# Projections as products of 32 output columns in four column tiles

## The chip, the cores and the metric

The kernel runs on the 8 cores of one Trainium2 chip. Each core works on one of the 8 sequences of the batch by itself, with the same program. A core has TensorE (matrix products), DVE (VectorE), ACT (ScalarE), POOL (GpSimd) and SP (SyncE), which go through their own lists of instructions and wait for each other by semaphores. The metric is the time of one execution on the device, in microseconds (us), of the slowest core.

## The reference

One layer of a transformer on `x` of 8 x 2048 x 1024, cut to what matters (`xn` is the layer norm of `x`, biases are added everywhere):

```
Q, K, V = xn @ Wq, xn @ Wk, xn @ Wv            # 16 heads of 64
scores  = Q K^T / 8 - 0.25 * log(distance), causal
x       = x + softmax(scores) V @ Wo
xn2     = layernorm(x)
W_real, W_imag = contraction of the small tensors G1, G2     # 512 x 512 each
x       = x + [xn2_r W_real^T - xn2_i W_imag^T, xn2_r W_imag^T + xn2_i W_real^T]
```

The last line is one product with a combined matrix `Wf` of 1024 x 1024. So there are five projections of 1024 to 1024: K, Q, V, O (with Wo) and F (with Wf).

## The kernel before, in words

A sequence is 16 tiles of 128 tokens, or 4 chunks of 512 queries. All products read bf16 and add up in f32 in PSUM. TensorE's work comes in three heads, each in an order of its own, and a written-out list (`PE_ORDER`) says how the heads are interleaved:

- **S**, scores. A step (chunk c, pair of heads p, key tile mt) has two products of 64 rows, one for each head of the pair, at tile positions (0, 0) and (64, 0): two row tiles at once. They write `stP`, ACT takes the exponential (L996, into `PT`) and DVE multiplies with the decay mask (L857). There are 320 steps.
- **V**, values. `attn_v` has, for a step, eight products into `pv` (L1142) and four row sums into `pr` (L1148). Each has 32 output columns and is placed in one of four column tiles, `tile_position=(0, x)` with x = 0, 32, 64, 96, and four of them run beside each other. Here one step makes three rounds of four products. Four steps are usually taken in a row.
- **G**, groups. A group fills one of two PSUM banks (`gp`) and is then evicted by DVE or ACT; a group waits for the eviction of the group before the last one. Groups of K and Q (L1057), V (L1067), O (L1093) and F (L1103) have 8 passes: one pass is one product of 128 rows, 128 output columns and 512 moving columns. Groups T (L1044, transposes of normed tiles, 8 small products), B (L1083, one tiny product) and N (L1078, column norms for a bound on the scores) stand among them. N has four products of 32 output columns and 512 moving columns in the four column tiles.

`make_plan` cuts the groups into pieces and spreads them over the steps. `make_orders` then runs a small model of the three engines with tasks, durations and dependences, and writes down the orders in which TensorE, ACT and DVE take their tasks; the chip follows these orders, with semaphores for the dependences. In the model (`run`), TensorE takes of the three heads the one that can start first. A head that is out of turn has to be earlier by `patience` (four values are tried, and the modelled end decides). The model adds 0.09 us where the kind of tiling changes; it knows three kinds, S, V (with N) and G.

The weights `Wo` are loaded over the place of `Wk` when the last K group is done. DVE also computes `Wf` (56 steps of element-wise work) beside the attention.

Of the kernel before, what the change touches and what calls it, by code (L numbers as in the profile page):

```python
# [15 lines left out]
SEQ, D, H, DK = 2048, 1024, 16, 64  # L16
NT = SEQ // 128
FT = D // 128
# [11 lines left out]
PATIENCE = (0.1, 0.15, 0.2, 0.3)  # L30
ROUNDS = 4
EXP_FIXED = 300


def trim(c, mt):
# [180 lines left out]
def make_orders(plan):  # L216
# [5 lines left out]
    pe, tasks = [], {}  # L222
# [119 lines left out]
    def run(late, patience):  # L342

        left = {k: len(of) for k, (_, _, of) in tasks.items()}
        ready = {k: 0.0 for k in tasks}
        could, order = {}, {}
        for e in ("act", "dve"):
            could[e], order[e] = [], []
        begun, pe_at, mode = set(), {}, None

        heads = {what: [(i, k) for i, k in enumerate(pe) if k[0] == what][::-1] for what in "SVG"}
        free = {"pe": 0.0, "act": 0.0, "dve": 0.0}

        def length(k, engine):

            return tasks[k][1] + (0.4 if engine == "act" and k[0] == "E" and k[1][0] == "T" else 0.0)

        def finish(k, t):
            more = [(k, t)]
            while more:  # L360
                k, t = more.pop()
                for u in users[k]:
                    ready[u] = max(ready[u], t)
                    left[u] -= 1
                    if left[u] == 0:
                        arrive(u, more)

        def arrive(u, more):
            engine, us, _ = tasks[u]
            if engine in ("dma", "end"):  # L370
                more.append((u, ready[u] + us))
            elif engine != "pe":
                for e in could if engine == "any" else [engine]:
                    could[e].append(u)

        for k, (engine, us, of) in tasks.items():
            if not of:
                more = []
                arrive(k, more)
                for x, t in more:  # L380
                    finish(x, t)
        while any(heads.values()) or could["act"] or could["dve"]:
            starts = []
            first = min([q[-1][0] for q in heads.values() if q], default=0)
            for what, q in heads.items():
                if q and left[q[-1][1]] == 0 and q[-1][0] < first + AHEAD:
                    wait = patience if q[-1][0] > first else 0.0
                    starts.append((max(free["pe"] + wait, ready[q[-1][1]]), "pe" + what))
            for engine in could:
                if could[engine]:  # L390
                    starts.append((max(free[engine], min(ready[k] for k in could[engine])), engine))
            t, engine = min(starts)
            if engine[:2] == "pe":
                k = heads[engine[2]].pop()[1]

                tiling = "V" if k[0] == "G" and k[1][0] == "N" else k[0]
                t += 0.09 if tiling != mode else 0.0
                mode, pe_at[k] = tiling, t
                free["pe"] = t + tasks[k][1]
                finish(k, free["pe"] + 0.17)  # L400
                continue
            k = min((k for k in could[engine] if ready[k] <= t), key=lambda k: (late[k], ready[k]))
            end = t + length(k, engine)
            for e in could if tasks[k][0] == "any" else [engine]:
                could[e].remove(k)
            begun.add(k)
            order[engine].append(k)
            free[engine] = end
            finish(k, end + 0.12)
        assert len(begun) == sum(e in ("act", "dve", "any") for e, _, _ in tasks.values())  # L410
        return free["pe"], order, pe_at

    best = None
    for patience in PATIENCE:
        pe_at = {k: 0.45 * i for i, k in enumerate(pe)}
# [19 lines left out]
def build_program():  # L435
# [16 lines left out]
    with ExitStack() as TOP:  # L452
# [574 lines left out]

        @blk.tensor
        def _(t):
            def group(lab, k0, k1):  # L1030

                what, ps, u = lab[0], bank(lab), GROUP_AT[lab]
# [3 lines left out]
                if what == "T":  # L1036
                    n = lab[1]
                    o = (n % 2) * 1024
                    if k0 == 0:
                        t.wait_ge(s_xn, n + 1)  # L1040
                        if n == 0:
                            t.wait_ge(s_ident, 16)
                    for k in range(k0, k1):
                        ins = t.transpose(ps[:, :].bitcast(BF16)[:, k * 128:(k + 1) * 128],  # L1044
                                          xnrot[:, o + k * 128:o + (k + 1) * 128], ident[:, 0:128])
                elif what in ("K", "Q"):
                    c, p = lab[1], lab[2]
                    if k0 == 0 and what == "K" and p == 0:
                        t.wait_ge(*evicted(("T", 4 * c + 3)))
                    if k0 == 0 and c == 0:  # L1050
                        piece = {0: "_a", 4: "_b"}.get(p)
                        if piece:
                            t.wait_ge(s_w["w" + what.lower() + piece], 16)
                    W = Wk if what == "K" else Wq
                    for k in range(k0, k1):
                        o = p // 4 * 4096 + k * 512 + p % 4 * 128
                        ins = t.matmul(ps[:, :], W[:, o:o + 128], xnTv[:, k, :],  # L1057
                                       start=(k == 0), stop=(k == FT - 1))
                elif what == "V":
                    i, half = lab[1], lab[2]  # L1060
                    if k0 == 0:
                        t.wait_ge(*evicted(("T", i)))
                        if i == 0:
                            t.wait_ge(s_w["wv_" + "ab"[half]], 16)
                    j = i % 4
                    for k in range(k0, k1):
                        ins = t.matmul(ps[:, :], xnTv[:, k, j * 128:(j + 1) * 128],  # L1067
                                       Wv[:, half * 4096 + k * 512:half * 4096 + (k + 1) * 512],
                                       start=(k == 0), stop=(k == FT - 1))
                elif what == "N":  # L1070
                    n = lab[1] * 4 + lab[2]
                    if k0 == 0:
                        t.wait_ge(s_sq, 4 * n + 4)
                        if n == 0:
                            t.wait_ge(s_ident, 16)
                    sq = squares(n)
                    for k in range(k0, k1):
                        ins = t.matmul(ps[32 * k:32 * k + 32, :], ident[:, 128:160], sq[:, k * 512:(k + 1) * 512],  # L1078
                                       start=True, stop=True, tile_position=(0, 32 * k), skip_group_check=True)
                elif what == "B":  # L1080
                    if k0 == 0:
                        t.wait_ge(s_bsel, 2 * lab[1] + lab[2] + 1)
                    ins = t.matmul(ps[:, 0:8], cols[:, 20:21].to_broadcast([128, 128]),  # L1083
                                   lsel[:, 8 * lab[2]:8 * lab[2] + 8], start=True, stop=True)
                elif what == "O":
                    i, ch = lab[1], lab[2]
                    if k0 == 0 and ch == 0 and i % 4 == 0:
                        t.wait_ge(s_attn, PAIRS * (i // 4 + 1))
                        if i == 0:
                            t.wait_ge(s_w["wo_in"], 16)  # L1090
                    o = (i // 4) * PAIRS * 512 + (i % 4) * 128
                    for k in range(k0, k1):
                        ins = t.matmul(ps[:, :], attnT[:, o + k * 512:o + k * 512 + 128],  # L1093
                                       Wo[:, k * D + ch * 512:k * D + (ch + 1) * 512],
                                       start=(k == 0), stop=(k == FT - 1))
                elif what == "F":
                    i, ch = lab[1], lab[2]
                    if k0 == 0 and ch == 0:
                        t.wait_ge(*evicted(("T", NT + i)))
                        if i == 0:  # L1100
                            t.wait_ge(s_wfr, 16)
                    for k in range(k0, k1):
                        ins = t.matmul(ps[:, :], xn2Tv[:, i % 2, k], Wf[:, k * D + ch * 512:k * D + (ch + 1) * 512],  # L1103
                                       start=(k == 0), stop=(k == FT - 1))
                if k1 == PASSES[what]:
                    ins.then_inc(s_grp, 1)

# [121 lines left out]
```

## Time and profile before

| what | value |
|---|---|
| time, median of 3 runs (lowest, highest) | 562.12 us (561.31, 563.0) |
| span of the profiled execution, slowest core | 559.8 us |
| spans of all cores | 555.4 to 559.8 us |
| busy: TensorE, DVE, ACT, POOL | 517.1, 461.3, 381.9, 38.3 us |
| products of TensorE | 6096 |
| TensorE's granted clock, mean of the slowest core | 0.996 |

The span runs from the first to the last instruction of a core; the time of an execution also holds what lies around it. Durations in a row are those of single instructions, which overlap: a product is listed with the time until its result has landed, while the next one has already begun. So the distance between starts says more of TensorE than its busy time.

### The profile page before, as it was taken

To read this page: it belongs to the slowest core of one execution; us is meant where nothing else is said; L and a number is where in the kernel's file an instruction comes from. 1 tells how busy PE (TensorE), PEld (TensorE's weight loads), DVE (VectorE), ACT (ScalarE), POOL (GpSimd) and SP (SyncE) were. 2 spreads that over 40 slices of the span, in tenths; PEclk is the share of its full clock that TensorE was granted. 3 is DMA by queue.
4 is the path that set the end of the run, shared out by engine and by line. 5 is a ranking of instruction groups with operands and counts; after the bars stand their busy time and mean duration, and the time that the engine had idled before them with its cause. 6 is when DMAs were issued, how large, how long until landed. Compare 5 with 4: busy or idle time off the path is not lost.

```text
span 559.8 us, 16753 instructions; the slowest of 8 cores (555.4 to 559.8 us)
## 1 busy us (share of the span) xinstructions
PE 517.1 (92%) x6096; PEld 241.2 (43%) x6096; DVE 461.3 (82%) x830; ACT 381.9 (68%) x526; POOL 38.3 (7%) x51
## 2 busy tenths in 40 slices
PE   1798989899999999989999999999999999999986
PEld 1334444344443444444444444444545444444442
DVE  5645999999999999887777887887888888888683
ACT  3425776778888879866767777777778777786010
POOL 7000000000000000000000020201101011111110
PEclk9999999999999999989999999999999999999999
DMA  8999231000120000010000089756566666457574
GB/s 200 187 170 253 78 114 39 3 2 2 40 78 2 8 34 1 2 47 33 1 3 2 1 121 185 150 137 148 135 152 152 152 151 141 97 130 171 146 153 150
DMA packets 16479, 52.77 MB, mean 94 GB/s; under 512 B 2000, under 2 KB 2000, under 8 KB 15632
## 3 DMA queue, kind: packets, MB, share of 16 engines
q0 software_dynamic: 7328, 28.05, 27.5%
q1 hardware_dynamic: 9072, 23.65, 12.7%
q8 instruction: 52, 0.85, 0.7%
q14 instruction: 27, 0.22, 0.1%
HBM read 51.69 MB, written 8.39 MB: 107 GB/s over the span
## 4 chain that ended last, share of the span: by engine, by line
PE 69%; DVE 9%; ACT 8%; issue 7%; DMA 5%; DVEq 0%; ACTq 0%; POOLq 0%
PE gp L1057 18%; PE stP L1118 11%; PE pv L1142 10%; PE gp L1093 8%; PE gp L1067 8%; PE gp L1103 8%; ACT PT L996 5%; PE pr L1148 4%; DMA Wo<-wo 3%; PE gp L1044 2%; DMA x<-bfn 1%; DVE stat L700 1%; DVE x L773 1%; DVE V L748 1%; DVE attnT L874 1%
## 5 line engine op out<-in xcount | busy, mean ns | idle before, releaser
L996 ACT ACTIVATE PT<-stP,negc 128x1024 bf16<-128x1024 f32 (+1 forms) x320 | 301.4, 983 | 81.8 <-PE stP L1120 80.1
L857 DVE TENSOR_TENSOR PT<-PT,decay 128x1024 bf16<-128x1024 bf16 (+1 forms) x320 | 190.7, 603 | 35.0 <-ACT PT L996 33.2
L1142 PE MATMUL pv<-PT,V 128*32 128x256 bf16 (+3 forms) x2560 | 101.4, 258 | 1.5 <-DVE PT L857 0.5
L1118 PE MATMUL stP<-QT,KT 64*128 64x512 bf16 (+1 forms) x320 | 94.5, 350 | 5.2 <-ACT PT L996 5.0
L1120 PE MATMUL stP<-QT,KT 64*128 64x512 bf16 (+1 forms) x320 | 95.1, 352 | 0.0
L1148 PE MATMUL pr<-PT,ones 128*32 128x256 bf16 (+3 forms) x1280 | 81.2, 257 | 0.7 <-issue 0.7
L1067 PE MATMUL gp<-Wv,xnT 128*128 128x512 bf16 x256 | 67.3, 385 | 8.6 <-DVE V L748 5.0
L1142 PEld LDWEIGHTS pv<-PT,V 128*32 128x32 bf16 x2560 | 56.7, 96 | 38.2 <-issue 35.9
L1057 PE MATMUL gp<-xnT,Wk 128*128 128x512 bf16 x256 | 66.7, 389 | 2.5 <-ACT xnT L968 2.0
L1057 PE MATMUL gp<-xnT,Wq 128*128 128x512 bf16 x256 | 65.0, 380 | 1.0 <-DVE KT L755 0.9
L1093 PE MATMUL gp<-Wo,attnT 128*128 128x512 bf16 x256 | 63.3, 380 | 2.4 <-DVE x L773 1.7
L1103 PE MATMUL gp<-Wf,xn2T 128*128 128x512 bf16 x256 | 63.6, 380 | 2.0 <-DVE outb L782 1.2
L1118 PEld LDWEIGHTS stP<-QT,KT 64*128 64x128 bf16 x320 | 22.6, 93 | 70.4 <-issue 67.3
L874 DVE TENSOR_TENSOR attnT<-pv,recip 64x512 bf16<-64x512 f32 x64 | 44.0, 687 | 4.8 <-ACT recip L1006 3.9
L1067 PEld LDWEIGHTS gp<-Wv,xnT 128*128 128x128 bf16 x256 | 21.6, 99 | 38.5 <-issue 20.7
L1103 PEld LDWEIGHTS gp<-Wf,xn2T 128*128 128x128 bf16 x256 | 22.8, 97 | 34.0 <-issue 11.4
L1057 PEld LDWEIGHTS gp<-xnT,Wq 128*128 128x128 bf16 x256 | 23.1, 98 | 32.3 <-issue 8.7
L1057 PEld LDWEIGHTS gp<-xnT,Wk 128*128 128x128 bf16 x256 | 22.6, 99 | 33.2 <-issue 12.6
L1093 PEld LDWEIGHTS gp<-Wo,attnT 128*128 128x128 bf16 x256 | 22.0, 97 | 34.4 <-issue 13.8
L1044 PE MATMUL gp<-ident_s,xnrot 128*128 128x128 bf16 x256 | 23.3, 233 | 14.3 <-DVE xnrot L710 13.7
L1148 PEld LDWEIGHTS pr<-PT,ones 128*32 128x32 bf16 x1280 | 34.6, 97 | 1.3 <-issue 0.8
L782 DVE TENSOR_TENSOR outb<-gp,x 128x512 f32<-128x512 f32 x32 | 22.1, 690 | 9.9 <-PE gp L1103 9.3
(71 smaller groups left out, 432.1 us busy)
## 6 DMA issues: line engine op xcount, KB each, us to landing
xrot<-x SPq DMA_DIRECT2D x21, 512.0 KB, 4.5
x<-bfn POOLq DMA_DIRECT2D x16, 512.0 KB, 6.4
out<-outb SPq DMA_DIRECT2D x32, 256.0 KB, 3.3
xrot<-bo POOLq DMA_DIRECT2D x12, 512.0 KB, 5.8
xfirst<-x SPq DMA_DIRECT2D x4, 512.0 KB, 6.2
Wk<-wk POOLq DMA_DIRECT2D x2, 1024.0 KB, 21.3
Wq<-wq POOLq DMA_DIRECT2D x2, 1024.0 KB, 27.0
Wv<-wv POOLq DMA_DIRECT2D x2, 1024.0 KB, 32.6
```

The source lines that it names most:

```text
L857: v.tensor_mul(pt, pt, decay[:, off + no:off + 512].unsqueeze(1).to_broadcast([128, 2, 512 - no])).then_inc(s_pm, 1)
L874: ins = v.tensor_mul(out, pv[x:x + 64, :].rearrange("p (d m q) -> p d m q", d=2, q=64), recip[x:x + 64, :].rearrange("p (m q) -> p m q", q ...
L996: a.activation(p_tile(g, no), st_tile(g, no), AF.Exp, bias=negc[:, c * 8 + p % 2 * 4 + p // 2:][:, 0:1]).then_inc(s_exp, 1)
L1044: ins = t.transpose(ps[:, :].bitcast(BF16)[:, k * 128:(k + 1) * 128], xnrot[:, o + k * 128:o + (k + 1) * 128], ident[:, 0:128])
L1057: ins = t.matmul(ps[:, :], W[:, o:o + 128], xnTv[:, k, :], start=(k == 0), stop=(k == FT - 1))
L1067: ins = t.matmul(ps[:, :], xnTv[:, k, j * 128:(j + 1) * 128], Wv[:, half * 4096 + k * 512:half * 4096 + (k + 1) * 512], start=(k == 0), st ...
L1093: ins = t.matmul(ps[:, :], attnT[:, o + k * 512:o + k * 512 + 128], Wo[:, k * D + ch * 512:k * D + (ch + 1) * 512], start=(k == 0), stop=( ...
L1103: ins = t.matmul(ps[:, :], xn2Tv[:, i % 2, k], Wf[:, k * D + ch * 512:k * D + (ch + 1) * 512], start=(k == 0), stop=(k == FT - 1))
L1118: t.matmul(stP[g % 2][:, no:512], KT[0:64, ks:ks + 128], QT[0:64, qs + no:qs + 512], start=True, stop=True, tile_position=(0, 0))
L1120: t.matmul(stP[g % 2][:, 512 + no:1024], KT[64:128, ks:ks + 128], QT[64:128, qs + no:qs + 512], start=True, stop=True, tile_position=(64, ...
L1142: t.matmul(pv[x:x + 32, half * 256 + no // 2:(half + 1) * 256], V[:, vo + h * 64 + half * 32:vo + h * 64 + half * 32 + 32], p_part(g, h, a ...
L1148: ins = t.matmul(pr[x:x + 32, no // 2:256], ones32[:, :], p_part(g, h, a, no), start=first, stop=last, tile_position=(0, x), skip_group_ch ...
```

## The change

The passes of K, Q, V, O and F are each issued as four products of 32 output columns, in the four column tiles. Operands, sums and results are the same, and so is the order of the passes in a group. The planner's model now has the tilings as they are: rows (S), columns (V, N and the five projections) and whole (T and B). It charges 0.1 us for a change. The charge comes on top of the true earliest start, without the patience, which is now only used for the choice; a charge in the choice is there too, but its constant `CHANGE` is zero. The orders of all engines follow from that model.

```diff
+CHANGE = 0.0
...
+        def tiling(k):
+
+            return {"S": "rows", "V": "columns"}.get(k[0]) or ("whole" if k[1][0] in "TB" else "columns")
+
...
                     wait = patience if q[-1][0] > first else 0.0
+                    wait += CHANGE if tiling(q[-1][1]) != mode else 0.0
                     starts.append((max(free["pe"] + wait, ready[q[-1][1]]), "pe" + what))
...
-                tiling = "V" if k[0] == "G" and k[1][0] == "N" else k[0]
-                t += 0.09 if tiling != mode else 0.0
-                mode, pe_at[k] = tiling, t
+                t = max(free["pe"], ready[k]) + (0.1 if tiling(k) != mode else 0.0)
+                mode, pe_at[k] = tiling(k), t
...
+            def by_columns(ps, lhs, rhs, k):
+
+                for j in range(4):
+                    ins = t.matmul(ps[32 * j:32 * j + 32, :], lhs[:, 32 * j:32 * j + 32], rhs, start=(k == 0),
+                                   stop=(k == FT - 1), tile_position=(0, 32 * j), skip_group_check=True)
+                return ins
...
-                        ins = t.matmul(ps[:, :], W[:, o:o + 128], xnTv[:, k, :],
-                                       start=(k == 0), stop=(k == FT - 1))
+                        ins = by_columns(ps, W[:, o:o + 128], xnTv[:, k, :], k)
```

The V, O and F projections (L1067, L1093, L1103) are changed in the same way as the K and Q ones in the last lines.

## Rows read from the trace of the kernel before

**Rows 1.** The page: span, and busy time of each engine.
```profile
span 559.8 us, 16753 instructions; the slowest of 8 cores (555.4 to 559.8 us)
PE 517.1 (92%) x6096; PEld 241.2 (43%) x6096; DVE 461.3 (82%) x830; ACT 381.9 (68%) x526; POOL 38.3 (7%) x51
```

**Rows 2.** Busy times by stage: stretch, its length, busy us of each engine.
```profile
0.00:60.00 60.00, 42.30 (x253) 19.72 (x255) 34.44 (x64) 25.07 (x38) 10.08 (x18) 1.00 0.92 198
60.00:230.00 170.00, 160.89 (x1963) 73.18 (x1961) 165.91 (x318) 136.91 (x212) 0.00 (x0) 1.00 0.10 30
230.00:512.00 282.00, 273.84 (x3588) 129.20 (x3587) 230.36 (x401) 213.09 (x264) 23.08 (x27) 0.99 0.45 101
512.00:560.00 48.00, 40.06 (x297) 19.12 (x295) 30.56 (x50) 6.83 (x16) 5.09 (x6) 0.99 0.64 154
```

**Rows 3.** Waits of DVE, 60 to 230 us: in total, times, longest.
```profile
DVE KT L755 <- PE gp L1057: 0.4, 1, 0.4
```

**Rows 4.** Waits of all engines, 230 to 512 us.
```profile
ACT PT L996 <- PE stP L1120: 63.4, 88, 3.0
...
DVE PT L857 <- ACT PT L996: 29.0, 39, 1.7
...
PE stP L1118 <- ACT PT L996: 2.3, 10, 0.5
```

**Rows 5.** TensorE's timeline from 281.45 us: start, length of the piece, instructions.
```profile
281.45 1.04 PE L1057 MATMUL gp<-xnT,Wk 128*128 128x512 bf16 x4
282.41 0.40 PE L1142 MATMUL pv<-PT,V 128*32 128x256 bf16 x8
282.64 0.28 PE L1148 MATMUL pr<-PT,ones 128*32 128x256 bf16 x4
...
283.41 0.39 PE L1142 MATMUL pv<-PT,V 128*32 128x256 bf16 x8
...
283.84 0.39 PE L1118 MATMUL stP<-QT,KT 64*128 64x512 bf16 x1
```

**Rows 6.** Groups of products by form: one of the five projections.
```profile
L1093 PE MATMUL gp<-Wo,attnT 128*128 128x512 bf16 x256 | 63.3, 380 | 2.4 <-DVE x L773 1.7 <-DVE outb L782 0.3 <-DMA Wo<-wo 0.3
```

**Rows 7.** TensorE's timeline around four norms.
```profile
277.08 1.02 PE L1057 MATMUL gp<-xnT,Wq 128*128 128x512 bf16 x4 [0.85 <-DVE KT L755]
278.04 0.40 PE L1078 MATMUL gp<-sqb,ident_s 128*32 128x512 bf16 x4
278.37 0.39 PE L1118 MATMUL stP<-QT,KT 64*128 64x512 bf16 x1
...
278.69 1.04 PE L1057 MATMUL gp<-xnT,Wq 128*128 128x512 bf16 x4
```

**Rows 8.** Timeline of the weight loads in a run of values.
```profile
282.64 0.22 PEld L1142 LDWEIGHTS pv<-PT,V 128*32 128x32 bf16 x8
```

**Rows 9.** TensorE's timeline: first and last change between projections and values or norms.
```profile
34.85 0.40 PE L1078 MATMUL gp<-sqb,ident_s 128*32 128x512 bf16 x4
...
518.83 0.82 PE L1103 MATMUL gp<-Wf,xn2T 128*128 128x512 bf16 x3
```

**Rows 10.** TensorE's timeline: transposes behind a projection, the first and the last.
```profile
65.71 1.03 PE L1067 MATMUL gp<-Wv,xnT 128*128 128x512 bf16 x4
66.58 0.61 PE L1044 MATMUL gp<-ident_s,xnrot 128*128 128x128 bf16 x8
...
547.26 0.61 PE L1044 MATMUL gp<-ident_s,xnrot 128*128 128x128 bf16 x8
548.47 0.81 PE L1103 MATMUL gp<-Wf,xn2T 128*128 128x512 bf16 x3 [0.60 <-DVE outb L782]
```

**Rows 11.** TensorE's timeline: the first output projection.
```profile
339.40 0.81 PE L1093 MATMUL gp<-Wo,attnT 128*128 128x512 bf16 x3 [0.25 <-DMA Wo<-wo]
```

**Rows 12.** The page's DMA queue of instructions, and a late product in TensorE's timeline.
```profile
q8 instruction: 52, 0.85, 0.7%
...
475.06 0.20 PE L1148 MATMUL pr<-PT,ones 128*32 128x64 bf16 x1 [0.70 <-issue]
```

More of the change, by code:

```diff
@@ L1066, in group @@
                     for k in range(k0, k1):
-                        ins = t.matmul(ps[:, :], xnTv[:, k, j * 128:(j + 1) * 128],
-                                       Wv[:, half * 4096 + k * 512:half * 4096 + (k + 1) * 512],
-                                       start=(k == 0), stop=(k == FT - 1))
+                        ins = by_columns(ps, xnTv[:, k, j * 128:(j + 1) * 128],
+                                         Wv[:, half * 4096 + k * 512:half * 4096 + (k + 1) * 512], k)
                 elif what == "N":
@@ L1092, in group @@
                     for k in range(k0, k1):
-                        ins = t.matmul(ps[:, :], attnT[:, o + k * 512:o + k * 512 + 128],
-                                       Wo[:, k * D + ch * 512:k * D + (ch + 1) * 512],
-                                       start=(k == 0), stop=(k == FT - 1))
+                        ins = by_columns(ps, attnT[:, o + k * 512:o + k * 512 + 128],
+                                         Wo[:, k * D + ch * 512:k * D + (ch + 1) * 512], k)
                 elif what == "F":
@@ L1102, in group @@
                     for k in range(k0, k1):
-                        ins = t.matmul(ps[:, :], xn2Tv[:, i % 2, k], Wf[:, k * D + ch * 512:k * D + (ch + 1) * 512],
-                                       start=(k == 0), stop=(k == FT - 1))
+                        ins = by_columns(ps, xn2Tv[:, i % 2, k], Wf[:, k * D + ch * 512:k * D + (ch + 1) * 512], k)
                 if k1 == PASSES[what]:
```

## The prediction

> **What bounds the kernel now.** I read the page first: one execution spans 559.8 us on its slowest core, and TensorE is busy for 92% of it [rows 1]. That busy time includes the latency of pipelined products, so it can't say how much is left to win. The busy times by stage come next [rows 2]: from 60 to 230 us DVE is busy for 165.9 of 170 us, from 230 to 512 us only for 230.4 of 282 us, while TensorE is busy throughout. The waits settle who leads. In the first of these stages DVE hardly waits for anybody: its longest wait in total is 0.4 us [rows 3]. In the second, ACT waits 63.4 us for scores from TensorE and DVE waits 29.0 us for ACT, while TensorE's scores wait only 2.3 us for ACT [rows 4]. So DVE sets the pace from 60 to 230 us and TensorE from 230 to 512 us. Before 60 us weights are loaded; after 512 us a chain of evictions, statistics and projections runs out.
>
> What TensorE does in its own stage is seen in its timeline [rows 5]. Four passes of a projection start at 281.45 us and the values at 282.41 us: 0.96 us for 4 x 0.216 us of streaming, so 0.10 us lies between the two kinds. Three steps of values and row sums take from 282.41 to 283.41 us, 0.333 us each, and after the fourth (283.74 us) the scores start at 283.84 us, again 0.10 us late. I went through all the starts of TensorE in this way, taking for each instruction its columns at 2.4 GHz off the distance to the next. Kinds of tiling change 541 times, and an undisturbed change has 95 to 110 ns, with 98 the usual value. That is about 54 us of the span.
>
> **What the change does to the passes.** The five projections have 256 passes each, [rows 6] shows one of the five. A pass becomes four products of 32 output columns in four column tiles: 1,280 passes become 5,120 products and as many loads, 7,680 more instructions in all. Does a round of four take as long as a pass? The values' steps have three rounds of 256 columns in 0.333 us at the most, 0.109 us in the steady rounds, against 0.1067 us for 256 columns at 2.4 GHz: 2.5 ns of overhead for a round [rows 5]. A whole pass has the same overhead, 0.216 against 0.2133 us. The norms are the very form in question, four products of 512 columns in four column tiles: they follow the four passes at 277.08 us by 0.96 us, and the scores follow them by 0.33 us, where a whole pass and a change would take 0.216 + 0.10 [rows 7]. So the last of four products ends some 10 ns later than a whole pass would, once at the end of a stretch. Loads are covered: eight loads of 32 columns go by in 0.22 us [rows 8], so four take 0.11 us beside 0.216 us of streaming. I take a round at 0.216 us, so nothing per pass. Bounds from the rows: nothing below, and 11 ns above, which is what the first round of a run costs over the later ones (two rounds in 0.23 us from 282.41 us, against 0.22). What no row shows is four tiles streaming the same operand, and rounds of 512 columns in a row.
>
> **Which changes of tiling go.** Every change between a projection and values or norms goes: 120 of the 541, the first at 34.85 us, the last at 518.83 us [rows 9]. By stage: 4 up to 60 us, 53 from 60 to 230 us, 59 from 230 to 512 us, 4 later. Transposes and bounds stay whole products. They used to follow a projection without loss (four passes from 65.71 us, the transpose at 66.58 us) and now change the tiling; that adds 40 changes, 9, 19 and 9 in the last three stages, of which [rows 10] shows the first and the last transpose after a projection.
>
> **The sum by stage.**
> From 230 to 512 us: 59 removed x 0.098 = 5.8 us; 19 added x 0.098 = 1.9 us; 66 of the 113 stretches that hold projections alone, like that from 278.69 us [rows 7], end 10 ns later, 0.7 us. Left: 3.2 us. One piece of it is lost: the output projection waits for its weights at 339.40 us [rows 11], whose load is only issued when the last keys are done, so the 4 changes saved in those 18 us (0.4 us) turn into a longer wait there. This gives 2.8 us.
> From 60 to 230 us: TensorE saves (53 - 9) x 0.098 - 0.4 = 3.9 us. Work of DVE hides it, 165.9 of 170 us busy, and none of that work gets shorter. Bounds: nothing, and 3.9 us if the order lets some of DVE's filling work move behind 230 us. I take 0.5 us, near the lower end, since DVE waits so little [rows 3].
> After 512 us: 9 changes are added by the transposes. The projections behind the last one wait 0.60 us for DVE anyway [rows 10], so most of these are hidden; bounds 0 and 0.9 us, taken as 0.2 us, with the 10 ns at the ends of groups in it. Before 60 us: 4 go, 3 come; nothing.
> Sum: 2.8 + 0.5 - 0.2 = 3.1 us.
>
> **The orders.** All three engines' orders are planned anew. The old planner put its patience (0.1 to 0.3 us) into the times of every pass taken out of turn and charged 0.09 us for changes between three kinds; the new one charges 0.1 us between the true tilings and puts patience only into the choice. The constant added to the choice is zero, so nothing favours fewer changes. How the new order falls can't be read from the trace. Its bounds are the waits of TensorE: beyond streaming and changes the starts leave some 14 us of waiting in each of the two stages, so 2 us either way is a modest shift of them. I take nothing for it. The span falls from 559.8 to 556.7 us; the median of the runs, 562.1 us, lies 2.3 us above this span, so I predict 559.0 us.
>
> **Rivals.**
> *Hidden (0.25).* DVE keeps the first stage, and half of the gain of the second goes into waits: 1.4 - 0.2 = 1.2 us, 560.9 us. For it: TensorE's waits for evictions and for ACT are spread over both stages. Against it: ACT waits 63.4 us for TensorE, so a TensorE that is early is used [rows 4].
> *More than the sum (0.08).* The whole 3.9 us of the first stage gets through and the new order takes 2 us of waits: 3.1 + 3.4 + 2 = 8.5 us, 553.6 us. Against it: DVE's 165.9 us [rows 2].
> *A round costs more than a pass (0.08).* If each round of four cost 11 ns more, the 590 passes from 230 to 512 us would take 6.5 us more and those before and after perhaps another 2 us, so 559.0 + 8.5 = 567.5 us, slower. It decides from 2.8 us / 590 = 5 ns on. Against it: the steady rounds of values have 2.5 ns in all [rows 5].
> *Bare loads where a stretch opens (0.03).* If the three further loads of 27 ns stood bare at the start of the 66 stretches of projections alone, 66 x 0.08 = 5.3 us would be lost in TensorE's stage: 564.3 us. Against it: the four norms open theirs after the same 0.10 us as any other [rows 7]. The Trainium skill, TensorEngine Tiling (Array Packing), section Restrictions, says that column tiling turns off the fast weight load, which whole weights may use; the rows leave that no place to show.
> *Instructions come late (0.05).* 52 blocks carried the instructions of 12,192 products and loads, 234 to a block, so there will be some 33 more, and each has less time to arrive. At 475.06 us one product waited 0.70 us with nothing to wait for in the program [rows 12]; I take it for such a block. One late block in five of 85 would cost 12 us: 571 us. It decides from five late ones.
> *A worse order (0.05).* 5 us of new waits in TensorE's stage: 564 us.
>
> **How the numbers follow.** The forecast, a gain of 2 to 6 us, has what is left, 0.46, and its own range is 556 to 560.4 us. 0.3%, or 1.7 us, is about what a measurement of this kernel can tell from no change. Faster by more (below 560.4 us): 0.46 + 0.08 and a small part of the hidden case, 0.57. Within it: the rest of the hidden case, 0.22. Slower (above 563.8 us): the last four, 0.21. The range takes in the bounds of the stages and of the order: 554.5 us below, 565 us above.
>
> **What would show it.** Right: starts of rounds 0.216 us apart in the projections' products; values following a projection without 0.10 us; about 460 changes of tiling; DVE still near 98% from 60 to 230 us. Wrong: rounds above 0.221 us; idle time of TensorE without a wait in the program; longer waits of TensorE at evictions where changes went; an end of the second stage no earlier than now.

## The result and the profile after

The changed kernel takes 569.74 us (median of 4 runs), the one before 562.39 us in runs beside it. One of the 4 took 633.21 us with the cores of one die at a granted clock of 0.82 to 0.85; without it the median is 569.48 us, and all medians and ratios from here on leave such runs out. The ratio is 1.012, interval 1.0082 to 1.0159. That is slower by 7 us, outside the forecast range of 554.5 to 565 us. The profiled execution of the changed kernel took 567.57 us. All eight cores are longer, 560.2 to 566.0 us, where they were 555.4 to 559.8 us.

The page of the changed kernel, the lines that answer to [rows 1], then the instruction queue's, then one projection, which answers to [rows 6]:

```profile
span 566.0 us, 24433 instructions; the slowest of 8 cores (560.2 to 566.0 us)
PE 518.1 (92%) x9936; PEld 258.8 (46%) x9936; DVE 462.1 (82%) x829; ACT 381.3 (67%) x527; POOL 38.3 (7%) x51
...
q8 instruction: 82, 1.34, 0.9%
...
L1038 PE MATMUL gp<-Wo,attnT 128*32 128x512 bf16 x1024 | 66.0, 384 | 5.6 <-issue 1.7
```

Products and loads went from 12,192 to 19,872, as meant. The blocks that carry instructions went from 52 to 82. The output projection's 1,024 products now have 5.6 us of idle time before them, where its 256 passes had 2.4 us, and in the largest part of it, 1.7 us, TensorE waited for nothing that the profile shows.

Busy times by stage, for the stretches and in the columns of [rows 2]:

```profile
0.00:60.00 60.00, 40.83 (x678) 21.31 (x682) 33.09 (x61) 23.58 (x36) 10.09 (x18) 1.00 0.94 198
60.00:230.00 170.00, 162.41 (x3172) 79.26 (x3168) 162.87 (x311) 137.77 (x213) 0.00 (x0) 1.00 0.11 31
230.00:512.00 282.00, 269.34 (x5252) 133.65 (x5244) 231.40 (x403) 209.58 (x259) 22.24 (x26) 0.99 0.46 100
512.00:560.00 48.00, 42.66 (x802) 23.24 (x802) 33.16 (x56) 10.41 (x20) 5.93 (x7) 1.00 0.65 143
```

TensorE was busy for 273.8 us between 230 and 512 us; now it is busy for 269.3 us and less of its work is done by then. ACT waits less for scores than it did [rows 4], 57.3 us, but less of its work lies in the window (259 instructions, not 264). The loss is idle time of TensorE in its own stage. Its waits from 320 us to the end, by what they waited for (total, times, longest):

```profile
PE gp L1038 <- issue: 3.0, 5, 1.2
PE gp L1038 <- DVE outb L787: 2.2, 5, 0.6
PE pv L1150 <- issue: 1.9, 2, 1.0
PE gp L1038 <- DVE x L778: 1.4, 2, 0.9
PE gp L1038 <- DMA Wo<-wo: 1.3, 1, 1.3
PE pr L1156 <- issue: 1.2, 1, 1.2
```

"issue" is time without a wait in the program: 6.1 us in three of these rows, more than all the other waits together. The timeline shows one such piece of idle time (start, length, instructions, idle before):

```profile
407.45 0.39 PE L1150 MATMUL pv<-PT,V 128*32 128x256 bf16 x8
407.67 0.28 PE L1156 MATMUL pr<-PT,ones 128*32 128x256 bf16 x3
409.17 0.27 PE L1156 MATMUL pr<-PT,ones 128*32 128x256 bf16 x1 [1.22 <-issue]
```

Three of a round's four row sums are issued; the fourth, which needs nothing that the third did not, comes over a microsecond late. It is the picture of the one 0.70 us gap in [rows 12]. Counting such pieces of 0.45 us or more from 320 us to the end, in all cores' timelines:

| kernel | us on cores 0 to 7 | mean |
|---|---|---|
| before | 0, 0, 0, 0, 0, 0, 0, 0.7 | 0.1 |
| changed | 5.5, 3.3, 2.9, 2.2, 4.8, 5.0, 6.2, 6.7 (38 pieces) | 4.6 |

There is a second loss, earlier. The timeline of core 1 in the changed kernel:

```profile
233.52 0.44 PE L1056 MATMUL gp<-ident_s,xnrot 128*128 128x128 bf16 x5 [0.81 <-DVE V L753]
...
235.95 1.47 PE L1038 MATMUL gp<-Wv,xnT 128*32 128x512 bf16 x12 [1.39 <-DVE xnT L741]
237.35 0.60 PE L1093 MATMUL gp<-lsel,cols_s 128*128 128x8 f32 x2
```

TensorE has nothing to do twice in 2.5 us, and the 12 products after that, three rounds, take 1.40 us to the next start instead of 3 x 0.216 us. The stretches of core 1 show the reason; the number before the DMA share is the granted clock:

```profile
230.00:233.00 3.00, 2.71 (x48) 0.96 (x36) 2.92 (x6) 0.53 (x1) 0.00 (x0) 1.00 0.00 0
236.00:239.00 3.00, 3.00 (x26) 1.22 (x30) 2.98 (x6) 1.63 (x4) 0.00 (x0) 0.50 0.05 8
```

The clock is granted at half, 1.2 GHz, from 235.8 to 239.3 us, after the two idle pieces. Six of the eight cores show this at the same place, between 235.8 and 244.1 us. Cores 0 and 6 have the same two waits and keep the full clock; core 0 then waits for DVE:

```profile
240.14 0.40 PE L1150 MATMUL pv<-PT,V 128*32 128x256 bf16 x8 [1.50 <-DVE attnT L879]
```

DVE is busy throughout (2.92 and 2.98 of 3 us in the two stretches above), and steps 96 to 160 take 93.5 us on cores 0 and 6 as on cores 1, 3 and 4. So the loss here is TensorE's waiting for DVE; the half clock adds nothing on three of its six cores, and 0.3 to 1.2 us on the other three.

The following table has the stages of TensorE by its scores, as medians over the 8 cores of each profiled execution, in us: from the start to the first score, scores of steps 0 to 96 (some 36 to 204 us, DVE's stage), 96 to 160, 160 to 192 (the load of `Wo`), 192 to 319, and from there to the last product; the last two columns are the start of the last product on the median core and on the slowest. e1 to e14 are the experiments below.

| kernel | start | 0–96 | 96–160 | 160–192 | 192–319 | tail | median | slowest |
|---|---|---|---|---|---|---|---|---|
| before | 35.2 | 168.8 | 91.5 | 43.2 | 174.9 | 39.1 | 553.1 | 555.2 |
| changed | 35.7 | 169.1 | 93.5 | 44.6 | 175.7 | 41.0 | 559.1 | 562.5 |
| e1 | 35.6 | 169.4 | 93.5 | 42.7 | 175.9 | 39.1 | 556.4 | 561.3 |
| e3 | 35.6 | 169.7 | 90.9 | 45.6 | 179.0 | 39.3 | 560.8 | 566.4 |
| e4 | 35.8 | 168.4 | 91.6 | 42.9 | 174.4 | 39.3 | 552.4 | 553.7 |
| e5 | 36.0 | 168.9 | 93.5 | 43.3 | 171.7 | 39.2 | 553.1 | 554.5 |
| e6 | 36.1 | 168.8 | 91.5 | 42.8 | 174.7 | 39.1 | 553.4 | 554.7 |
| e10 | 35.8 | 168.7 | 90.9 | 43.4 | 172.5 | 39.2 | 550.7 | 552.8 |
| e11 | 35.4 | 168.4 | 91.6 | 42.5 | 174.3 | 39.1 | 551.5 | 553.5 |
| e14 | 35.9 | 168.9 | 90.9 | 44.5 | 177.1 | 40.1 | 557.1 | 560.0 |

The changed kernel loses 2.0 us in 96 to 160, where the hole at 236 us is, and 4.1 us from there on (1.4 + 0.8 + 1.9), where a gain was forecast.

### The profile page after: what moved, and what is told of

It is laid out like the page before. It is cut to its first block, busy times and chain, and to the rows that moved or that the text cites. A ratio compares the mean times of both kernels' runs of the same rounds, so it can differ in the third digit from the quotient of the medians.

```text
span 566.0 us, 24433 instructions; the slowest of 8 cores (560.2 to 566.0 us)
## 1 busy us (share of the span) xinstructions
PE 518.1 (92%) x9936; PEld 258.8 (46%) x9936; DVE 462.1 (82%) x829; ACT 381.3 (67%) x527; POOL 38.3 (7%) x51
## 4 chain that ended last, share of the span: by engine, by line
PE 73%; DVE 8%; DMA 6%; issue 6%; ACT 5%; DVEq 0%; SPq 0%; ACTq 0%; POOLq 0%
PE gp L1038 44%; PE stP L1126 12%; PE pv L1150 10%; PE pr L1156 4%; ACT PT L1001 4%; DMA Wo<-wo 3%; PE gp L1056 2%; DMA x<-bfn 2%; DMA xfirst<-x 1%; DVE PT L862 1%; DVE V L753 1%; DVE attnT L879 1%; DVE outb L787 1%; DVE xnrot L715 1%; DVE x L778 1%
## 5 line engine op out<-in xcount | busy, mean ns | idle before, releaser
L862 DVE TENSOR_TENSOR PT<-PT,decay 128x1024 bf16<-128x1024 bf16 (+1 forms) x320 | 190.5, 605 | 35.7 <-ACT PT L1001 33.3
L1038 PE MATMUL gp<-Wv,xnT 128*32 128x512 bf16 x1024 | 67.3, 381 | 8.6 <-DVE V L753 5.2
L1038 PE MATMUL gp<-xnT,Wk 128*32 128x512 bf16 x1024 | 70.1, 387 | 2.0 <-ACT xnT L973 1.7
L1038 PE MATMUL gp<-Wo,attnT 128*32 128x512 bf16 x1024 | 66.0, 384 | 5.6 <-issue 1.7
L1038 PE MATMUL gp<-Wf,xn2T 128*32 128x512 bf16 x1024 | 65.5, 380 | 1.7 <-DVE outb L787 1.0
L1038 PE MATMUL gp<-xnT,Wq 128*32 128x512 bf16 x1024 | 65.1, 380 | 1.3 <-DVE KT L760 1.0
L1038 PEld LDWEIGHTS gp<-Wo,attnT 128*32 128x32 bf16 x1024 | 25.4, 97 | 34.8 <-issue 17.3
L1038 PEld LDWEIGHTS gp<-Wv,xnT 128*32 128x32 bf16 x1024 | 25.1, 96 | 34.2 <-issue 18.1
L1038 PEld LDWEIGHTS gp<-Wf,xn2T 128*32 128x32 bf16 x1024 | 26.0, 96 | 29.6 <-issue 10.9
L1038 PEld LDWEIGHTS gp<-xnT,Wq 128*32 128x32 bf16 x1024 | 26.1, 96 | 29.0 <-issue 8.9
L1038 PEld LDWEIGHTS gp<-xnT,Wk 128*32 128x32 bf16 x1024 | 25.4, 97 | 28.8 <-issue 12.2
L1156 PEld LDWEIGHTS pr<-PT,ones 128*32 128x32 bf16 x1280 | 35.9, 98 | 0.5
```

The source lines that it names most:

```text
L862: v.tensor_mul(pt, pt, decay[:, off + no:off + 512].unsqueeze(1).to_broadcast([128, 2, 512 - no])).then_inc(s_pm, 1)
L1038: ins = t.matmul(ps[32 * j:32 * j + 32, :], lhs[:, 32 * j:32 * j + 32], rhs, start=(k == 0), stop=(k == FT - 1), tile_position=(0, 32 * j) ...
L1156: ins = t.matmul(pr[x:x + 32, no // 2:256], ones32[:, :], p_part(g, h, a, no), start=first, stop=last, tile_position=(0, x), skip_group_ch ...
```

## The experiments

Two theories stood against each other. **Supply**: the rounds are as quick as forecast, but 7,680 more instructions arrive late where transfers are under way, from about 320 us on. **Orders**: the newly planned orders are worse, and the instructions matter little. A third, that a round of four costs more than a pass, had to be kept in view.

### Parts of the change alone

e1 keeps O and F as whole passes, e2 keeps K, Q and V whole; the planner is told the truth in both. In e1 most products by columns come before the transfers begin, in e2 among them.

```diff
e1: -   return {...}.get(k[0]) or ("whole" if k[1][0] in "TB" else "columns")
    +   return {...}.get(k[0]) or ("whole" if k[1][0] in "TBOF" else "columns")
    -   ins = by_columns(ps, attnT[...], Wo[...], k)          # and F likewise
    +   ins = t.matmul(ps[:, :], attnT[...], Wo[...], start=(k == 0), stop=(k == FT - 1))
e2: the same with "TBKQV", and K, Q, V whole
```

> Two theories of the 7 us loss. Supply: TensorE runs out of instructions, because the fetch of each block of its program is late while data transfers are heavy (from 330 us on), and it now uses up a block faster. Orders: the newly planned orders are worse. Here only K, Q and V go by columns, O and F stay whole products, so nearly all added instructions lie before 330 us; the model is told so. Supply: idle time of TensorE without a wait in the program from 230 us on stays below 2 us, time 559 to 562 us. Orders: 566 to 570 us, as with the whole change.

> The other half: only O and F go by columns, so all 3,072 added instructions (12 blocks) lie behind 330 us. Supply: 6 to 9 us of idle time of TensorE without a wait in the program, time 566 to 570 us, all of the loss. Orders: also slower, 566 to 570 us, but by waits in the program, with idle time without a wait as before, below 2 us.

e1: 566.84 us, ratio 1.0091 (1.0062 to 1.0121). e2: 565.31 us, 1.0039 (1.0007 to 1.0071). Both lose. The pieces of idle time without a wait, counted as above, have a mean of 1.1 us a core in e1 (0 to 2.4) and 2.9 us in e2 (0.7 to 8.4), less than half of the 6 to 9 us that I had expected there. e1 was a miss for the supply theory: it loses with few such pieces. Its stage 96 to 160 is 2.0 us longer, with the same hole at 236 us and the clock at half on four cores. So the orders have a part in it, and one that goes with K, Q and V.

e3 has all projections by columns but the planner as before; e4 has whole passes but the new charge and choice, with K, Q, V, O and F called whole.

```diff
e3: -   t = max(free["pe"], ready[k]) + (0.1 if tiling(k) != mode else 0.0)
    -   mode, pe_at[k] = tiling(k), t
    +   tiling = "V" if k[0] == "G" and k[1][0] == "N" else k[0]
    +   t += 0.09 if tiling != mode else 0.0
    +   mode, pe_at[k] = tiling, t
e4: the kernel before with the new planner, and
    +   return {...}.get(k[0]) or ("whole" if k[1][0] in "TBKQVOF" else "columns")
```

> All five projections by columns, but with the planner of the kernel before, so all orders are the old ones. Supply: still 566 to 570 us, with 6 to 9 us of idle time without a wait from 230 us on. Orders: the 3 us that I had forecast come out, 558 to 560 us.

> The planner's part alone: whole products, charge of 0.1 us on the true start, patience only in the choice, tilings as they are in this kernel. Supply: within 2 us of the kernel before, 560.5 to 564.5 us. Orders: 566 to 570 us.

e3: 568.95 us, 1.0133 (1.0092 to 1.0173). e4: 559.96 us, 0.9962 (0.9936 to 0.9987). On the old orders, with 461 changes of tiling where before has 541, the products by columns lose as much as the whole change does: 5.1 us a core in pieces without a wait. e3 has no loss in 96 to 160 (90.9 us), so the hole belongs to the orders newly planned for columns, and 192 to 319 is 4.1 us longer, so the late instructions don't. The planner alone is worth 2.4 us (0.7 to 3.6 us by the interval), though its orders have 589 changes of tiling.

### Fewer transfers

The 32 transfers that add the biases of O and F to tiles of 512 KB run from 320 us on. e5 is the changed kernel without them, e6 the kernel before without them: both leave out these two bias additions.

```diff
...
-            for i in range(4):
-                plus_bo(i)
-            for i in range(NT):
-                plus_bf(i)
-                if i + 4 < NT:
-                    plus_bo(i + 4)
...
-                        v.wait_ge(s_xb[i % 4], 16 * (i // 4 + 1))
+                        v.wait_ge(s_res[i % 4], 16 * (i // 4 + 1))
...
-                        v.wait_ge(s_fb[i % 4], 16 * (i // 4 + 1))
```

> The whole change, with the 32 transfers left out that add the (zero) biases of O and F to tiles in SBUF, 512 KB each, from 322 us on; evictions wait for the plain loads. Leaves out the bias additions. Supply: fetches start earlier, idle time of TensorE without a wait in the program from 320 us on falls from 4 to 8 us to below 2.5 us on each core, and the time stands within 1.5 us of the control. If the products by columns themselves make the idle time: it stays at 4 to 8 us, and the time stays 6 us or more above the control.

> Control: the kernel before with the same transfers left out (no bias additions of O and F). Both theories: 1 to 4 us below the kernel before, from the end, where an eviction waits for such a transfer.

e5: 559.49 us, 0.9952 (0.9928 to 0.9976). e6: 559.81 us, 0.9953 (0.9938 to 0.9967). Without the transfers the changed kernel falls by 10 us and the old one by 2.6 us. TensorE's waits in e5 from 320 us to the end:

```profile
PE gp L1019 <- DVE outb L768: 1.7, 4, 0.5
PE gp L1019 <- issue: 1.4, 1, 1.4
PE gp L1019 <- DVE x L760: 1.4, 2, 0.9
```

Of the 6.1 us of "issue" one piece of 1.4 us is left on this core, 0.5 us in the mean of the eight (changed kernel 4.6). The stage 192 to 319 is 3.0 us shorter than e6's: the saved changes of tiling come through when instructions do. The hole stays: 96 to 160 is 93.5 us again, and the two gains and losses cancel.

What the transfers do to the supply can be read from the packets of the instruction queue. Each is a block of 16 KB. TensorE's recorded instructions (loads, products and those on semaphores) are 13,303 before and 20,983 after the change, 256 for each of the 52 and 82 blocks. So I counted, for fetch n from 0 on, how many instructions beyond 256 n TensorE had started when the fetch began.

| kernel | 60–230 us | 320–345 us | 345–512 us |
|---|---|---|---|
| before | 241 | 340 | 242 |
| changed | 238 | 376 (highest 443) | 301 |
| e5 | 238 | 288 | 238 |

Medians over fetches and cores. The count stays at some 240 where little else is transferred, in all three. With the transfers a fetch starts 60 to 140 instructions later.

Where TensorE comes to a late block can be counted too. At all 38 pieces of idle time of the changed kernel, and at the one in [rows 12], TensorE had started 187 or 188 instructions beyond a multiple of 256, that is 443 or 444 in the count above; the 37 other pauses of 0.45 us or more from 320 us on, those with a wait, all lie elsewhere. And each of the 38 ends 2.2 to 3.0 us after a fetch began (34 of them within 2.6 us): the one shown above at 409.17 us after a fetch at 406.87 us, others at 334.46 after 332.25, 453.81 after 451.57, 530.58 after 528.28. So a fetch has to begin at least some 2.2 us before TensorE comes to 443. From 320 to 512 us it begins 7.3 us before (median) in the old kernel and 3.4 us in the changed one.

### The same orders, by columns and whole

e4's orders have no hole at 236 us, so columns can be tried on them. e14 is e4 with all projections by columns; e10 is e14 and e11 is e4, both without the bias additions of O and F.

```diff
e14, against e4, and O, F, V in the same way:
-                        ins = t.matmul(ps[:, :], W[:, o:o + 128], xnTv[:, k, :],
-                                       start=(k == 0), stop=(k == FT - 1))
+                        ins = by_columns(ps, W[:, o:o + 128], xnTv[:, k, :], k)
e10, e11: the edit of e5 on e14 and on e4
```

> Orders of the planner's part alone, all five projections by columns, without the 32 bias transfers (no bias additions of O and F). 488 changes in the list instead of 589. Here fetches are early and the hole of the new orders near 236 us is not there. If saved changes are worth their price where TensorE sets the pace: 3 to 5 us below the control with the same orders. If other engines take their place: within 1.5 us of it.

> Control for the run above: the same orders with whole products, without the bias transfers (no bias additions of O and F). 2 to 3 us below the planner's part alone, 557 to 559 us, as the kernel before gained 2.5 us from leaving them out.

> All five projections by columns on the orders of the planner's part alone, complete, with the bias transfers. No hole near 236 us here. If late instructions alone cost the rest: 4 to 7 us of idle time without a wait from 320 us on, time 563 to 567 us, against 556.7 us without the transfers. If the new orders were most of the loss: 558 to 561 us.

| | whole | by columns |
|---|---|---|
| with the bias transfers | e4 559.96 (0.9936 to 0.9987) | e14 568.84 (1.0045 to 1.0177) |
| without them | e11 558.57 (0.9891 to 0.9948) | e10 556.67 (0.9859 to 0.9921) |

This is the table that decides it. Without the transfers columns are 1.9 us faster, between the two cases that I had expected (192 to 319 by 1.8 us, 488 changes of tiling against e4's 589). With them columns are 8.9 us slower, and e14 is above the 563 to 567 us expected; e4 and e14 ran at different times, and by their ratios to the kernel before, which ran beside each, it is 8.4 us. The transfers cost whole products 1.4 us and products by columns 12.2 us. Idle time without a wait: 0 in e4 and e11, 0.9 us a core in e10, 4.1 us in e14. The cores' pieces lie at different places and the slowest core counts; in e14's profiled execution the median core ends 4.7 us later than e4's, the slowest 6.3 us, and that execution (565.17 us) was below the median of its runs.

The hole is not there on these orders. The stretch of core 1 in e10 that was at half clock in the changed kernel:

```profile
236.00:239.00 3.00, 2.58 (x42) 1.42 (x42) 3.00 (x7) 2.91 (x6) 0.00 (x0) 1.00 0.02 5
```

Full clock, 42 products where there were 26, and 96 to 160 takes 90.9 us.

### A transfer load in the quiet stage

If any transfers delay the fetches, a load in the quiet stage should show it. e7 adds to the changed kernel 40 copies of 512 KB from 60 us on, one at a time, e8 the same to the kernel before; e13 has four of them under way at once.

```diff
...
+            for n in range(40):
+                if n:
+                    g.wait_ge(s_load, 16 * n)
+                g.dma_start(out=dscr, in_=dx[n % NT * 128:(n % NT + 1) * 128, :]).then_inc(s_load, 16)
...
```

> The whole change, with 40 more transfers of 512 KB (rows of x to a scratch tensor in HBM), one after the other, from 60 us on, where the DMA engines are otherwise quiet. Supply: between 60 and 230 us, where the changed kernel has no idle time without a wait, 2 to 6 us of it appear on most cores. If such idle time belongs to the late work (O and F) rather than to the load: still 0.

> Control: the kernel before with the same 40 transfers. Supply: its blocks last longer, so below 1 us of idle time without a wait between 60 and 230 us. If the transfers slow TensorE in any other way, such as its reads: the same idle time as with columns.

> As the run with 40 quiet transfers, but up to four of them in flight at once, as late in the kernel. Supply: now 2 to 6 us of idle time without a wait between 60 and 230 us on most cores. If the additions of the bias transfers, and not the load, make fetches late: at most 1.5 us, as with one in flight.

Single runs: e7 570.66, e8 565.01, e13 643.33 us. The stretch of e7, core 1:

```profile
60.00:230.00 170.00, 161.47 (x3154) 78.61 (x3150) 161.12 (x308) 135.95 (x213) 17.10 (x34) 1.00 0.44 139
```

139 GB/s now flow in this stage (31 in the changed kernel), as much as after 320 us. But only three cores have a piece without a wait, of 0.5 to 0.8 us; I had expected 2 to 6 us. The fetches start at 278 (238 without the load), highest 413: delayed, but seldom by enough. e8 has no such piece there. So the direction is right and the rate of traffic alone doesn't set the delay. e13 overshot. Its tiles of `x` came late, as DVE's waits on core 7 show:

```profile
DVE stat L709 <- DMA xrot<-x: 50.3, 5, 15.1
```

So its time tells nothing of the supply, and the granted clock was 0.81 in the stage on this core:

```profile
60.00:230.00 170.00, 109.14 (x1868) 50.74 (x1857) 95.03 (x184) 77.12 (x127) 19.80 (x40) 0.81 0.80 150
```

But its late blocks can be counted as above. Fetches started at 358, and every core has pieces without a wait between 60 and 230 us, 6.1 to 16.3 us a core; all 32 come 187 to 189 instructions beyond a multiple of 256 and end 2.2 to 3.4 us after a fetch began. Plain copies are enough, then, and the additions of the bias transfers aren't needed for it. The delay goes with the mean busy share of the core's 16 DMA engines, the next-to-last number of such a row, rather than with GB/s: shares of 0.10 (changed kernel, 60 to 230 us), 0.44 (e7), 0.61 (changed kernel from 345 us), 0.79 (e13) and 0.84 (changed kernel, 320 to 345 us) have fetches at 238, 278, 301, 358 and 376, and the last four all move 133 to 148 GB/s (means of the cores).

### Columns only where little is transferred, and fewer changes by the planner

e9 is e4 with K, Q and V by columns for chunks 1 to 3 alone; e12 is e4 with a constant in the choice.

```diff
e9: +                        if c >= 1:
    +                            ins = by_columns(ps, W[:, o:o + 128], xnTv[:, k, :], k)
    +                        else:
    +                            ins = t.matmul(...)
e12: -CHANGE = 0.0
     +CHANGE = 0.2
```

> Orders of the planner's part alone; K, Q and V of chunks 1 to 3 go by columns, the rest as whole products. Changes of tiling fall from 589 to 519 in the list, nearly all before 330 us, where the DMA engines are quiet. Supply: idle time without a wait stays below 2 us from 60 us on. If saved changes are worth their 0.098 us: 70 of them less the ends of stretches, 5 us, 555 to 557 us. If DVE and ACT take the place of most of them: 559 to 561 us, as the planner's part alone, with more waiting of TensorE from 60 to 320 us.

> Whole products, and the planner's constant for a change in the choice at 0.2 us instead of 0: 493 changes in the list, as few as the change by columns has, without one more instruction. If fewer changes are worth 0.098 us each: 555 to 558 us. If the later starts of scores that this brings cost as much: 560 to 563 us.

e9: 560.58 us, 0.9969 (0.9939 to 0.9999), the same as e4. It has 519 changes of tiling instead of 589, which at 98 ns is 6.9 us, and nothing comes of it in the end (steps 0 to 160 are 1.6 us shorter than in e4, 160 to 319 are 2.7 us longer): up to 230 us DVE sets the pace (TensorE's waiting from 60 to 230 us, worked out from its starts as in the prediction, rises from e4's 10.7 to 13.9 us), and from 320 us on there are 2.1 us a core of idle time without a wait. e12 gave 568.09 and 564.30 us, too few runs for an interval; 493 changes, and TensorE's waits rose to 15.5 us from 60 to 230 us. Fewer changes by a less willing planner are no gain either.

### The bias by POOL

If the bias transfers are the trouble, POOL might add the biases. e15 is e14 with that, e16 is e4 with it.

```diff
-                g.dma_start(out=res_tile(i), in_=dbo.partition_broadcast(128),
-                            accum_op=ALU.add).then_inc(s_xb[i % 4], 16)
+                g.tensor_add(res_tile(i), res_tile(i), boB[:, :]).then_inc(s_xb[i % 4], 1)
```

> The same as the run before it, but POOL adds the biases from two rows that are loaded once, instead of the 32 transfers; complete. If that clears the DMA engines without hurting DVE: 556 to 559 us. If POOL's additions slow DVE down or come late: 562 us or more.

> Control for it: whole products on the same orders, biases added by POOL; complete. 557.5 to 560 us, and 1 to 3 us above the run with columns, as without the bias transfers. If POOL hurts DVE: 562 us or more.

e15: 599.3 us, 1.0668 (1.0628 to 1.0709). e16: 600.76 us, 1.0694 (1.0639 to 1.0748). Both lose some 40 us, in another place. DVE's mask products on whole tiles and some of the additions, from 400 to 500 us of e16, by line and shape (busy, mean ns of one, idle before):

```profile
L875 DVE TENSOR_TENSOR PT<-PT,decay 128x1024 bf16<-128x1024 bf16 x51 | 53.5, 1062 | 4.2 <-ACT PT L1014 4.1
...
L689 POOL TENSOR_TENSOR x<-x,bfB 128x1024 f32<-128x1024 f32 x6 | 15.3, 2554 | 37.6 <-DVE xnrot L728 37.6
```

The same stretch of the kernel before:

```profile
L857 DVE TENSOR_TENSOR PT<-PT,decay 128x1024 bf16<-128x1024 bf16 x57 | 38.4, 683 | 6.8 <-ACT PT L996 6.4
```

Such a product takes 1,062 ns in the mean instead of 683 ns. The mean is of two kinds: on all cores from 320 us on, 637 products that overlap no addition take 680 ns, as before, and the 271 that overlap one take 1,860 ns. That is 34 products a core with 1.18 us more each, 40 us, as much as the loss. The Trainium skill, GPSIMD Engine Reference, section Key points, says that POOL shares its interfaces to on-chip memory with DVE and that DVE instructions with two inputs there contend; these rows agree. The experiment says nothing of the supply, except that columns are not slower than whole products here (599.3 against 600.8 us), with TensorE waiting for DVE in both.

## Why the prediction was wrong

**What bounds the kernel**: right. TensorE's stage gave back what it saved when nothing else was in the way (e10 against e11: 1.8 us in 192 to 319, where 29 changes fewer are 2.8 us at 98 ns and 0.9 us goes to late instructions; e5 against e6: 3.0 us, where 26 fewer are 2.5 us), and DVE's stage hid it (e9; 168.8 and 169.1 us before and after).

**What a round costs**: right. Later rounds of a run start 215.8 ns apart in the mean, where a whole pass had 215.9. Four products over one operand, 512 columns each, in rounds without pause: the cases that no row had shown. The 11 ns were the upper bound and aren't there. One term was small: a stretch of projections alone ends some 11 ns late before scores and 20 ns before transposes, not 10.

**Changes of tiling**: an undisturbed one is 98 ns in both kernels, and values follow a projection without one. The timeline of the changed kernel, to be held against [rows 5]:

```profile
282.75 1.05 PE L1038 MATMUL gp<-xnT,Wk 128*32 128x512 bf16 x16
283.62 0.39 PE L1150 MATMUL pv<-PT,V 128*32 128x256 bf16 x8
283.84 0.28 PE L1156 MATMUL pr<-PT,ones 128*32 128x256 bf16 x4
```

Four rounds take 0.87 us to the first value, 4 x 0.216, where [rows 5] had 0.96. The count was off: 500 changes are left, not 460. The 460 were counted on the old orders, and e3, which has those, has 461; the newly planned orders have 39 more.

**DVE's stage**: the 0.5 us were 0; 168.8 us became 169.1. DVE is busy for 162.9 of 170 us there, 96% and not near 98%. Its longest wait in total there is 1.2 us (0.4 in [rows 3]):

```profile
DVE PT L862 <- ACT PT L1001: 1.2, 4, 0.5
```

**The step that failed: "Instructions come late".** It stood among the rivals with 0.05, and the sum had nothing for it. The reasoning weighed it by one gap of 0.70 us in 52 blocks, as a rate of late blocks, and asked for five late ones to decide it. That the gap was a late block was right (187 or 188 beyond a multiple of 256, as all the others). But before the change a fetch that starts late (340 in the stretch of the `Wo` load) nearly always arrives in time, since a block lasts long enough: 7.3 us from a fetch to its need, where 2.2 us are the least. The change keeps the rate of work and raises the instructions of a pass from two to eight, so a block is used up in less time, 3.4 us are left, and the same delay by the transfers runs into the end. That is a threshold, not a rate: 0.1 us a core became 4.6 us, with 38 pieces on eight cores, nearly five late blocks a core of 1.0 us each (the rival had 17 of 0.7 us). The prediction had the numbers to see it coming (blocks, instructions, the DMA share of the last two stages in [rows 2]) and didn't put them side by side by stage. e5 and e6, and the four kernels on e4's orders, show that it is the transfers that make the instructions late: with them columns cost 8.9 us, without them they gain 1.9 us.

**The orders**: taken at nothing, with 2 us either way as bounds, and "A worse order" held at 0.05 with 5 us. The bounds were about right, in both signs. The planner's change alone is 2.4 us faster (e4). Its orders for columns have the hole at 236 us, 2.0 us in 96 to 160 in the changed kernel, e1 and e5 alike, where TensorE waits for DVE; cores that keep the full clock there lose the same. On e4's orders neither the hole nor the half clock is there.

**Left open.** The 4.1 us lost after 160 steps aren't split between idle pieces, the half clock that follows some of them (core 0 at 343.6 us, core 5 at 524.0 us) and a core that waits longer at the end. The delay of a fetch goes with the busy share of the DMA engines, but how they hold it up is not shown. e1's loss beyond the hole, 1.0 us in 192 to 319, is only partly found in its 1.1 us of idle pieces.

## What to carry to other kernels

A change that splits products for a cheaper tiling has to be priced in instructions too: count the blocks of the instruction queue, how many instructions a block lasts for by stage, and how late its fetch starts where other transfers run, before taking the gain. A stall that shows once in a profile can be the edge of a threshold, so ask how far from it the kernel is rather than how often it happened. Where a planner and the code it plans change together, run each alone: here the planner's half was the gain (559.96 us, faster than both kernels), and the products' half was the loss.

## What the runs showed of the hardware

- TensorE's instructions come in blocks of 16 KB, 256 to a block by the count of records. In the kernels seen, a block's fetch starts some 240 instructions past 256 n, 300 to 376 with transfers under way; TensorE came to a late block at 443 to 445, and the idle time ended 2.2 to 3.0 us after the fetch began in the changed kernel.
- How late a fetch starts went with the busy share of the DMA engines (0.44 and 278, 0.79 and 358), at about the same GB/s (137 and 148).
- Four column tiles streaming the same operand in rounds of 512 columns cost no more than one whole product: 215.8 ns.
- Waits of 0.81 and 1.39 us in 2.5 us came before a granted clock of 0.50 for 3.4 us or more on six of eight cores; on the other two the same waits left it at 1.00.
- DVE's products of two bf16 tiles of 128 x 1024 took 680 ns, and 1,860 ns where they overlapped one of POOL's additions of 128 x 1024 f32, some 2.5 us each.
